# A three-stage transformer kernel: from turns to listed steps, with three kinds of work on other engines

## What was changed

The turns are gone. Each engine's queue is a written-out list of steps with batch numbers, in an order of its own, and every step waits only for what it needs. The first stage runs ahead of the others by several batches. PSUM is one tensor of eight banks, with a new home for each use.

Besides the order: the casts to the high halves of the normalised rows (`high`) go from ScalarE to GpSimd; gelu's high half goes from ScalarE to VectorE; modulation stays on ScalarE; the high halves of five weights are made on ScalarE; the two output projections become three fp16 passes, with the low half of their input made on VectorE; the head-wise copies that VectorE made are part of one ScalarE cast with a broadcast; the row maxima are sent as one fp16 part and not two; the root takes nine short steps and not eleven; the query and key product and the value product are separate steps; x arrives in three loads.

```diff
-        S = [ctx.enter_context(nc.psum_tensor(f"scores{k}", [128, 2, 512], F32)) for k in range(2)]
-        G = ctx.enter_context(nc.psum_tensor("general", [128, 4, 512], F32))
+        PS = ctx.enter_context(nc.psum_tensor("banks", [128, 8, 512], F32))
...
-        w_proj = sb("w_proj", [128, J, C])
-        w_o1 = sb("w_o1", [128, J, C])
+        w_out = {s: [sb(f"w_out_{s}{n}", [128, J, C], F16) for n in "hl"] for s in "AC"}
...
+            def high(s, b):
+                pool.wait_ge(sems[s, "x32"], b + 1)
+                for step in {"A": ("qk", "vp"), "M": ("fc1a", "fc1b"), "C": ("qkv",)}[s]:
+                    free(pool, s, step, b - 1)
+                pool.tensor_copy(xh[s][:], x32[s][:]).then_inc(sems[s, "xh"], 1)
...
+            def high_parts(s, b):
...
+                act.copy(stk[s][:].rearrange("p (h k d) -> p h k d", k=4, d=16)[:, :, 0:2, :],
+                         heads16(tmp[:]).unsqueeze(2).broadcast_to([128, heads, 2, D])).then_inc(sems[s, "hi"], 1)
...
+            def gelu_high(b):
+                dve.wait_ge(sems["M", "gate"], b + 1)
+                free(dve, "M", "fc2", b - 1)
+                dve.tensor_copy(GH[:], Z[:]).then_inc(sems["M", "gh"], 1)
...
+            def outputs_low(s, b):
+
+                dve.wait_ge(sems[s, "oe"], b + 1)
+                free(dve, s, "o", b - 1)
+                dve.tensor_tensor(oT[s][1][:].rearrange("p j q -> p (j q)"), bank("ot_" + s)[:, 0:C],
+                                  oT[s][0][:].rearrange("p j q -> p (j q)"), ALU.subtract).then_inc(sems[s, "ol"], 1)
...
+            def take(use, *finished):
+
+                first, count = HOME[use]
+                for k in range(first, first + count):
+                    for signal, n in held.get(k, ()):
+                        pe.wait_ge(signal, n)
+                    held[k] = finished
...
-            def output(stage, b, w):
-
-                pe.wait_ge(sems[stage, "oe"], b + 1)
-                take("o_" + stage, {stage: b})
-                for j in range(J):
-                    ins = pe.matmul(G[:, BANK["o_" + stage], 0:C], oT[stage][:, j, :], w[:, j, :], start=(j == 0), stop=(j == J - 1))
-                ins.then_inc(sems[stage, "o"], 1)
+            def project(s, b):
+
+                pe.wait_ge(sems[s, "oe"], b + 1)
...
+                take("o_" + s, (sems[s, "upd" if s == "A" else "res"], b + 1))
+                for i, (x_, w) in enumerate(passes(oT[s], w_out[s])):
+                    if i == 2:
+                        pe.wait_ge(sems[s, "ol"], b + 1)
+                    for j in range(J):
+                        ins = pe.matmul(bank("o_" + s)[:, 0:C], x_[:, j, :], w[:, j, :],
+                                        start=(i == 0 and j == 0), stop=(i == 2 and j == J - 1))
+                ins.then_inc(sems[s, "o"], 1)
...
-            def turn_pe(turn, masked):
...
+                scores("A", 3, 0, masked); out_to_channels("A", 1); queries_keys(4); to_channels("A", 5)
+                scores("A", 3, 1, masked); project("A", 1); shifted("A", 2, 0, masked); fc1(0, 0); pv_A(2); values(4)
...
+                scores("A", 5, 1, masked); project("A", 3); qkv_C(0); pv_A(4); values(6); fc2(1); max_to_rows("A", 5)
...
+                max_to_rows("C", 13); pv_C(12); qkv_C(14); to_channels("C", 15); shifted("C", 13, 1, masked)
+                shifted("C", 13, 0, masked); sums_to_tokens("C", 12); pv_C(13); qkv_C(15); stack_C(14)
...
+                out_to_channels("C", 14); sums_to_tokens("C", 15); project("C", 14); out_to_channels("C", 15)
+                project("C", 15)
```

More of the change, by code:

```diff
@@ L53 @@
 WS = 64.0
-OFF = {"A1": 0, "A2": 1, "A3": 2, "M1": 3, "M2": 4, "C1": 5, "C2": 6, "C3": 7}
-LAST = NB + OFF["C3"]
 RSQRT = 0x5F3759DF
+KT = 8
+ROTW = C + KV * D
+HOME = {
+    "ada1": (1, 1),
+    "ct_A": (1, 1),
+    "ct_C": (4, 1),
+    "fc1a": (7, 1),
+    "fc1b": (5, 1),
+    "fc2": (7, 1),
+    "flag": (3, 1),
+    "lp1": (6, 1),
+    "lp3": (2, 1),
+    "lp4": (0, 1),
+    "o_A": (1, 1),
+    "o_C": (4, 1),
+    "ot_A": (7, 1),
+    "ot_C": (2, 1),
+    "p0_A": (5, 2),
+    "p0_C": (0, 2),
+    "p1_A": (0, 2),
+    "p1_C": (2, 2),
+    "pv_A": (1, 1),
+    "pv_C": (1, 1),
+    "qk": (2, 1),
+    "qkv": (0, 1),
+    "s0_A": (5, 2),
+    "s0_C": (2, 2),
+    "s1_A": (3, 2),
+    "s1_C": (6, 2),
+    "tr_A": (6, 2),
+    "tr_C": (5, 2),
+    "ut_A": (3, 1),
+    "ut_C": (0, 1),
+    "v": (5, 1),
+    "xt_A": (0, 1),
+    "xt_C": (4, 1),
+    "xt_M": (4, 1),
+}
 def block_pair(nc, x, cond_t, mask, wqkv, qbias, vbias, sml, wproj, bproj, wada, bada_row, bada_col,
@@ L188, in block_pair @@
+        attention = "v tmp hi lo tr ev s0 s1 m0 m1 cm ct cev p0 p1 e0 e1 pv ou ut rp on ot oe ol o "
         sems = {}
-        for stage, steps in (("A", attention + "sq n2 qsc xg upd"),
-                             ("M", "stats mom vpe rstd xn xt x32 xh xl fc1a fc1b ua ub sqr z tanh gl gh glo fc2 xg upd res"),
-                             ("C", attention + "r1 r2")):
+        for stage, steps in (("A", norm + attention + "qk vp sq n2 r1 r2 r3 r4 r5 r6 r7 r8 r9 qsc upd xg res"),
+                             ("M", norm + "fc1a fc1b ua ub sqr z tanh gate gh glo fc2 upd xg res"),
+                             ("C", norm + attention + "qkv r1 r2 res")):
@@ L215, in block_pair, with free, bank, banks @@
[L215 to L227, removed]
+        def free(eng, stage, step, b):
+            if b >= 0:
+                eng.wait_ge(sems[stage, step], b + 1)
+        def bank(use):
+            return PS[:, HOME[use][0], :]
+        def banks(use):
+            return PS[:, HOME[use][0]:HOME[use][0] + 2, :]
@@ L229, in xrow, with x_arrived, slots @@
         def xrow(b):
-            return X[:, at(b), :].rearrange("p o c -> p (o c)")
+            return X[:, b, :]
+        def x_arrived(eng, b):
+            eng.wait_ge(x_in[0 if b < 2 else 1 if b < 6 else 2], 16)
         def heads16(ap):
             return ap.rearrange("p (h d) -> p h d", d=D)
-        def tiles(stage, par, first, count):
-            return qk[stage][:, par, first * 128:(first + count) * 128]
+        def slots(s, first, count):
+            start = first * 64 - (16 if first >= H else 0)
+            return stk[s][:, start:start + count * 64]
@@ L239, in block_pair, with part, tiles @@
+        def part(s, first, count, k):
+            return slots(s, first, count).rearrange("p (h k d) -> p h k d", k=4, d=16)[:, :, k, :]
+        def tiles(stage, b, first, count):
+            return qk[stage][:, b % 2, first * 128:(first + count) * 128]
         block = ctx.enter_context(nc.Block())
@@ L263, in _ @@
[L263 to L297, removed]
@@ L310, in _ @@
[L310 to L321, removed]
@@ new lines, in high, with low @@
+            def high(s, b):
[3 more added lines that the diff above has]
+                pool.tensor_copy(xh[s][:], x32[s][:]).then_inc(sems[s, "xh"], 1)
+            def low(s, b):
+                pool.wait_ge(sems[s, "xh"], b + 1)
+                for step in {"A": ("qk", "vp"), "M": ("fc1a", "fc1b"), "C": ("qkv",)}[s]:
+                    free(pool, s, step, b - 1)
+                pool.tensor_tensor(xl[s][:], x32[s][:], xh[s][:], ALU.subtract).then_inc(sems[s, "xl"], 1)
@@ new lines, in low_parts, with with_bias @@
+            def low_parts(s, b):
+                pool.wait_ge(sems[s, "hi"], b + 1)
+                pool.wait_ge(sems[s, "tmp"], b + 1)
+                tmp = heads16((tmpA if s == "A" else tmpC)[:])
+                for first, count, k in ((0, H, 2), (H, H if s == "A" else KV, 0)):
+                    pool.tensor_tensor(part(s, first, count, k), tmp[:, first:first + count], part(s, first, count, 1),
+                                       ALU.subtract).then_inc(sems[s, "lo"], 1)
+            def with_bias(s, b):
+                pool.wait_ge(gb_in[s], 16 * (b + 1))
+                if s == "M":
+                    pool.wait_ge(sems["A", "res"], b + 1)
+                else:
+                    x_arrived(pool, b)
+                free(pool, s, "res", b - 1)
+                pool.tensor_tensor(xg[s][:], xrow(b), gb[s][:, b % 2, 1, :], ALU.add).then_inc(sems[s, "xg"], 1)
@@ L395, in _ @@
-            inverse_deviation("A", 0)
-            turns(turn_pool)
+            root("A", 0); root("A", 1); high("A", 0); low("A", 0); later_constants(); root("A", 2); high("A", 1)
+            low("A", 1); root("A", 3); root("A", 4); low_parts("A", 0); high("A", 2); low("A", 2); with_bias("A", 0)
+            root("A", 5); low_parts("A", 1); high("A", 3); low("A", 3); low_parts("A", 2); root("A", 6)
+            residual("A", 0); low_parts("A", 3); with_bias("A", 1); root("M", 0); high("A", 4); with_bias("M", 0)
@@ new lines, in _ @@
+            low("A", 4); high("M", 0); low("M", 0); root("A", 7); residual("A", 1); with_bias("A", 2); root("M", 1)
+            high("A", 5); low("A", 5); root("A", 8); low_parts("A", 4); residual("A", 2); with_bias("A", 3)
```

(234 more changed lines are left out.)

1337 lines of the change are left out of this document (673 added, 664 removed).

## The program it belongs to

```python
def _L0_cond_ref(x, cond_BD, attn_bias, ...):
    ada = (jax.nn.silu(cond_BD) @ Wada.T + bada).reshape(Bs, 1, 6, Cx)
    gamma1, gamma2, scale1, scale2, shift1, shift2 = [ada[:, :, i, :] for i in range(6)]
...
        qn = q / jnp.maximum(jnp.linalg.norm(q, axis=-1, keepdims=True), 1e-12) * sm
        kn = k / jnp.maximum(jnp.linalg.norm(k, axis=-1, keepdims=True), 1e-12)
        p = jax.nn.softmax(jnp.einsum('bhqd,bhkd->bhqk', qn, kn) + attn_bias, axis=-1)
        o = jnp.einsum('bhqk,bhkd->bhqd', p, v)
...
        return o @ Wproj.T + bproj
    x = x + attn(_ln(x) * (scale1 + 1.0) + shift1) * gamma1
    h = _gelu_tanh((_ln(x) * (scale2 + 1.0) + shift2) @ Wfc1.T + bfc1)
    return x + (h @ Wfc2.T + bfc2) * gamma2

def _L1_cond_ref(x, t_emb, W_ada, b_ada, Wq, Wkd, Wku, Wvu, Wo):
...
    scores = jnp.einsum('bhtd,bhsd->bhts', q, k_exp) / jnp.sqrt(HEAD_DIM)
    scores = jnp.where(mask[None, None], -jnp.inf, scores)
    y = jnp.einsum('bhts,bhsd->bhtd', jax.nn.softmax(scores, axis=-1), v_exp)
    return x + y.transpose(0, 2, 1, 3).reshape(B, T, C) @ Wo.T
```

## The kernel as it stood

| what | value |
|---|---|
| time before, median of 3 runs | 490.73 us (490.32 to 493.21) |
| the profiled execution's own time | 489.59 us |
| its span in the profile | 487.8 us |
| TensorE (PE) busy, matmuls | 379.4 us (78%), 4109 |
| VectorE (DVE) busy | 343.1 us (70%) |
| ScalarE (ACT) busy | 281.5 us (58%) |
| GpSimd (POOL) busy | 191.0 us (39%) |
| mean granted TensorE clock, as a share of full speed | 0.908 |

### Profiler output for the unedited kernel

One profiled execution on the slowest core, in us unless ns is written; L12 is line 12 of the kernel. 1 busy time (PEld: TensorE's weight loads), 2 busy tenths in 40 slices (PEclk: granted clock), 3 DMA queues, 4 the chain that ended last, 5 costly groups with the idle time before them and its releaser, 6 DMA issues. The chain is left out here.

```text
span 487.8 us, 11642 instructions
## 1 busy us (share of the span) xinstructions
PE 379.4 (78%) x4109; PEld 264.3 (54%) x4109; DVE 343.1 (70%) x843; ACT 281.5 (58%) x595; POOL 191.0 (39%) x300
## 2 busy tenths in 40 slices
PE   0277575859597979898988989898989898787655
PEld 0252344546466656666566757575756666464332
DVE  3426749474759797978888888989797947755531
ACT  1012333553656777776869595958677775863332
POOL 2012121334354555454554636273635535334100
PEclk9997665757698999999999999999999999999777
DMA  7931010101010100101010101101010101100000
GB/s 235 376 112 28 23 44 1 46 0 46 1 45 3 46 1 3 56 3 55 3 58 10 48 24 35 45 14 56 3 55 3 58 3 33 36 1 13 11 13 22
DMA packets 14722, 20.37 MB, mean 42 GB/s; under 512 B 3204, under 2 KB 9512, under 8 KB 14408
## 3 DMA queue, kind: packets, MB, share of 16 engines
q1 hardware_dynamic: 12582, 17.17, 11.1%
q10 hardware_dynamic: 2082, 2.44, 1.5%
HBM read 17.18 MB, written 2.16 MB: 40 GB/s over the span
## 5 line engine op out<-in xcount | busy, mean ns | idle before, releaser
L478 ACT ACTIVATE p_all<-scores 128x1024 f32<-128x1024 f32 x64 | 65.5, 1067 | 10.8 <-PE scores L1035 10.8
L365 POOL TENSOR_TENSOR gl<-z,gh 128x1024 f16<-128x1024 f32 x16 | 34.0, 2127 | 61.9 <-ACT gh L513 58.0
L352 POOL TENSOR_TENSOR stkA<-tmpA,stkA 128x256 f16<-128x256 f32 x32 | 21.5, 689 | 77.8 <-ACT stkA L483 77.8
L497 ACT ACTIVATE u<-general,b_fc 128x128 f32<-128x128 f32 x128 | 36.9, 385 | 11.4 <-PE general L1095 11.4
L1082 PE MATMUL general<-w_fc2h,gh 128*128 128x256 f16 x128 | 36.6, 286 | 3.2 <-POOL gl L365 3.2
L815 DVE TENSOR_REDUCE mx_A<-scores 128x8 f32<-128x1024 f32 x32 | 37.5, 1213 | 1.6 <-PE scores L1022 1.6
L465 ACT ACTIVATE sq<-general 128x512 f32<-128x512 f32 x16 | 9.6, 597 | 49.0 <-PE general L1110 49.0
L815 DVE TENSOR_REDUCE mx_C<-scores 128x8 f32<-128x1024 f32 x32 | 37.5, 1214 | 0.0
L1082 PE MATMUL general<-w_fc2h,gl 128*128 128x256 f16 x128 | 36.5, 285 | 0.0
L1095 PE MATMUL general<-xh_M,w_fc1h 128*128 128x128 f16 x256 | 35.4, 220 | 1.3 <-POOL xl_M L320 0.7
L1082 PE MATMUL general<-w_fc2l,gh 128*128 128x256 f16 x128 | 36.4, 284 | 0.0
(11 more groups left out here) (194 smaller groups left out, 1125.6 us busy)
## 6 DMA issues: line engine op xcount, KB each, us to landing
gb_A<-gamma_rows SPq DMA_DIRECT2D x16, 256.0 KB, 3.4
gb_M<-gamma_rows SPq DMA_DIRECT2D x16, 256.0 KB, 3.7
raw_fc<-in_wfc SPq DMA_DIRECT2D x2, 1024.0 KB, 9.9
out<-x_res SPq DMA_DIRECT2D x16, 128.0 KB, 1.7
x_res<-in_x SPq DMA_DIRECT2D x1, 1792.0 KB, 16.3
p_all<-in_wada SPq DMA_DIRECT2D x4, 256.0 KB, 7.9
p_all<-in_wada SPq DMA_DIRECT2D x2, 512.0 KB, 9.2
raw_qkv<-in_wqkv ACTq DMA_DIRECT2D x1, 768.0 KB, 8.7
```

The costliest lines, as they stand in the source:

```text
L352: pool.tensor_tensor(stkA[:, k, :, 16 + 16 * k:32 + 16 * k], tmpA[:].rearrange("p (k h d) -> p k h d", k=2, d=D)[:, k], stkA[:, k, :, 0:16 ...
L365: pool.tensor_tensor(GLo[:], Z[:], GH[:], ALU.subtract).then_inc(sems["M", "glo"], 1)
L478: act.activation(P[stage][:, k], S[k][:], ACT.Exp).then_inc(sems[stage, f"e{k}"], 1)
L497: ins = act.activation(U[:, k, :], G[:, BANK["fc1" + ab], (k % 4) * 128:(k % 4 + 1) * 128], ACT.Identity, bias=b_fc1[:, k:k + 1], scale=1. ...
```

## Measured

The kernel now needs 8.4% less time.

The changed kernel takes 450.80 us (450.18 to 451.46, four runs) against 491.97 us (490.32 to 494.15) for the kernel before: a ratio of 0.916 (0.912 to 0.921), 41 us less.

The account below looks back on a forecast made before the run. TensorE was taken to bound the middle, and waits the fill and drain. 360 us of TensorE work at density 62.64/70 is 402 us; idle of 23 and 17 us makes 442 us, with 8 chances in 10 between 418 and 478.

Parts of the forecast that it names:

- Seven turns fill and seven drain the pipeline, and a turn lasts as long as its chain even where it holds little: Fill and drain: one batch per stage leaves TensorE idle 23 us of the first 40, 17 of the last 48.
- TensorE's work falls by 19 to 20 us: Two output projections: 40.6 us in fp32 become about 21 us in fp16, taking TensorE from 379 to about 360 us.
- That work is on the path: Whole kernel: TensorE's reduced work, 360 us, enters the forecast time at the steady density, as 402 us.
- TensorE bounds the middle: With all three stages running, TensorE is busy 62.64 of 70 us, VectorE 60.52, at full clock.
- The middle keeps the density of 62.64 of 70: TensorE's 360 us of work run at the steady density of 62.64/70, making 402 us.
- The idle of the first 40 us stays: Start of the kernel: TensorE's 23 us of idle time remain and are added to the sum.
- The idle at the end stays at 17 us: Last 48 us: TensorE's 17 us of idle time remain and are added to the sum.
- the sum: Whole kernel: 360 us at density 62.64/70 is 402 us; with idle of 23 and 17 us, 442 us.
- Some of the clock came back early: Early in the kernel, where the granted clock was 0.63 for 50 us, some clock would return; no size given.
- ScalarE loses more than it gains, GpSimd has room for the casts, and each cast lengthens the path: Moved casts: ScalarE's work falls on balance, GpSimd can take them, each lengthens the path from modulation to matmul; no sizes.
- The strongest way to the other side: Shared banks in fixed order hold TensorE at 32.71 of 50 for half the work, about 500 us; slower overall had 0.10.

## Afterwards

### Why the prediction was right

The forecast was 442 us, with 418 to 478 as the range, and faster as the likely outcome; the measured time is 450.80 us. The main cause of the gain is the order of the steps, each engine's written-out list in place of the 23 turns, together with the PSUM homes made for it (the banks that each use takes): the same work run in the old turns and the old homes took 479.08 us, 28 us more than in the lists, with TensorE busy equally long (366.9 and 367.8 us) and idle for 110.1 us instead of 81.8. The rest, some 13 us (2.6%), comes with the new work, and was measured in the old turns.

- Seven turns fill and seven drain the pipeline, and a turn lasts as long as its chain even where it holds little: right. Of the 28 us, 14.7 are idle time of TensorE in the first 130 us and 8.9 after 400 us. By 130 us the lists had 887 matmuls issued, the turns with the same work 682 and the kernel before 642.
- TensorE's work falls by 19 to 20 us: this term was mis-sized. It took the fp32 products' busy time, in which the last product of each group counts to its end, and put in its place the pace of the fp16 products, 0.11 us from start to start, which leaves that end out. In busy time the projections fell from 40.63 to 28.44 us, 12.2 us (1.27 and 0.89 us for each of 32 groups), and TensorE's total came to 367.8 us and not 360. From start to start the gain is about 0.30 us per group, 10 us.
- That work is on the path: only in part. With the projections alone put back into fp32 in the lists, TensorE had 8.6 us more to do, VectorE 10.5 us less, and the kernel took 455.80 us, 5 us more. In the old turns, the new work took 0.6 us of TensorE's time out of a steady turn of 23 us, and the turn became only 0.17 us shorter; the transposes of stage A then waited for GpSimd's low halves, 19.5 us in total instead of 6.1.
- TensorE bounds the middle: right in that it is the densest engine there, 0.885 busy from 130 to 400 us in the lists (238.97 of 270) and 0.886 before, but it is not the only bound, as the steady turn shows, which hardly followed it.
- The middle keeps the density of 62.64 of 70: nearly. From 40 to 400 us the lists have 315.6 of 360, 0.877. The idle of the first 40 us stays: right, 23.35 us against 23.17. The idle at the end stays at 17 us: it fell to 14.0 us.
- Put together, with 367.8 for 360 and nothing else changed, the sum gives 367.8 x 70 / 62.64 + 23 + 17 = 451 us. That it meets the measured time so well is partly luck: the sum counts the busy time of the first and last stretch at the middle's density, and the middle was a little less dense and the end a little denser than it assumed. Some of the clock came back early, as forecast (0.75 granted instead of 0.63 from 40 to 90 us), but from 130 to 400 us it was lower than before, 0.95 instead of 0.98.
- ScalarE loses more than it gains, GpSimd has room for the casts, and each cast lengthens the path: the totals are right (ScalarE 281.5 to 272.1 us, GpSimd 191.0 to 230.1, VectorE 343.1 to 330.5), and the path did not show. With these casts and gelu's high half all put back on ScalarE, in the lists, the kernel took 449.57 us, no different from 450.80.
- The strongest way to the other side was banks shared by many uses under a fixed order, about 500 us. By its own terms the sum is 516 us: half of 360 us of work at 32.71 of 50, half at 62.64 of 70, and 40 us of idle. It did not come about in the changed kernel, but the mechanism is real and larger than it was priced: the same work and homes under the order of the turns took 677.58 us, with TensorE idle for 229.1 us, and its granted clock down to 0.793.

### What to carry to other kernels

Where one pipeline of several stages runs in lock step, count the idle time of the densest engine by stretch: what a free order of steps can win back is mostly in the fill and the drain (23.6 of 28 us of idle time here), and the dense middle moves little (4.7 us). Order and buffer homes are one decision; a set of homes that serves one order well can cost more than a third of the time again under another (677.58 against 479.08 us here). Price a group of products before and after in one measure, busy time with busy time or steps with steps: here a busy time less a pace promised 19 to 20 us, and busy time fell by 12.2.

### What the runs showed of the hardware

In the lists, single VectorE instructions last as long as a GpSimd instruction that runs beside them. The normalisation of 128 x 256 elements took 399 ns in stage C of the kernel before and 901 ns on average in the changed kernel, where half of them took 464 ns or less and the longest 2277 (kernel before first):

```profile
L673 DVE TENSOR_SCALAR xn_C<-x_res,moments,rstd 128x256 f32<-128x256 f32 x16 | 6.4, 399 | 0.0
...
L619 DVE TENSOR_SCALAR xn_C<-x_res,moments_C,rstd_C 128x256 f32<-128x256 f32 x16 | 14.4, 901 | 8.4 <-POOL rstd_C L320 8.2
```

The timeline of the changed kernel at one of the long ones (start, duration, and in brackets the idle time before):

```profile
112.19 2.28 DVE L619 TENSOR_SCALAR xn_C<-x_res,moments_C,rstd_C 128x256 f32<-128x256 f32 x1
112.20 2.12 POOL L363 TENSOR_TENSOR gl<-z,gh 128x1024 f16<-128x1024 f32 x1
...
114.52 0.44 PE L1079 MATMUL banks<-idf,xn_C 128*128 128x128 f32 x2 [2.36 <-DVE xn_C L619]
```

VectorE's 0.4 us of work end only when GpSimd's low half of gelu has ended, and TensorE stands idle for 2.36 us behind it. Over the span, TensorE waited 8.0 us for this tile. Even a root step of 32 elements, 0.19 us otherwise, took 2.13 us beside GpSimd's low half of another batch (2.14 us, begun 0.06 us before it). In the old turns, with the same work, the root steps kept their 0.18 to 0.19 us. There it was the normalisation of stage M that ran beside GpSimd, at the low halves of stage A, and took 0.76 us (median of 16) instead of 0.40.

The Trainium skill, page "SBUF — State Buffer", section "Who interferes with whom", says that VectorE shares one pair of its SBUF ports with GpSimd, and that some VectorE instructions contend for it: tensor_scalar, copy and cast when they run in a two-port mode, and instructions with two inputs in SBUF while GpSimd reads SBUF. By the same section of the Trainium skill, whoever issues first has the pair for the whole instruction, and the other "fully blocks". The trace agrees on the blocking: 2.28 us for the blocked tensor_scalar beside 2.12 for the other. It doesn't settle who came first there: by the record the blocked instruction began 0.01 us before the other. What this costs the whole kernel was not measured by a run of its own.
